# The reciprocal root of the norms moved from a GpSimd power to Newton steps on VectorE

### What does this kernel compute?

```python
def _layernorm(x, axis=-1, eps=1e-05):
    m = jnp.mean(x, axis=axis, keepdims=True)
    v = jnp.var(x, axis=axis, keepdims=True)
    return (x - m) / jnp.sqrt(v + eps)
...
    x = x + _L0_gnn_ref(_layernorm(x, axis=-1), ..., src, dst, edge_type_8)
    x = x + _L0_ffn_ref(_layernorm(x, axis=-1)[None], ...)[0]
    x = x + _L1_gnn_ref(_layernorm(x, axis=-1), ..., src, dst, edge_type_16)
    x = x + _L1_ffn_ref(_layernorm(x, axis=-1)[None], ...)[0]
```

### What does the change do?

Both sweeps' powers leave GpSimd's program, and with them the semaphores `varied` and `rooted`. DVE adds epsilon per column and then computes the reciprocal root itself by `inverse_root`: a guess from the bits of the number, a shift and a subtraction from a constant, and three Newton steps of three operations, with a wait on its own semaphore after each stage. In the first sweep this is twelve stages of two operations at the end of the turn (the epsilon add among them); in the second it is eleven single operations after window 2, directly ahead of the operation that applies the root. Behind each of GpSimd's turn loops stands one small multiplication, after a wait for the last sum.

```diff
--- before.py
+++ after.py
@@ -119,6 +119,8 @@
     m.wincol = sb("wincol", [EP, 1])
     m.rounds = sb("rounds", [1, 2], I32)
     m.zeros = sb("zeros", [P, 1])
+    m.half = sb("half", [P, 2])
+    m.past_ring = sb("past_ring", [P, 2])
     m.ps = ctx.enter_context(nc.psum_tensor("ps", [P, 8, 512], F32))
 
     def carve(whole, start, *shape):
@@ -730,6 +732,32 @@
         self.sync, self.gpsimd, self.tensor, self.scalar, self.vector = sync, gpsimd, tensor, scalar, vector
 
 
+def inverse_root(stage, v, m, columns):
+
+
+
+    bits = m.mv[:, :, 1].bitcast(I32)
+    guess, root = m.rstd[:, :].bitcast(I32), m.rstd
+    for k in columns:
+        stage(v.tensor_scalar(guess[:, k:k + 1], bits[:, k:k + 1], 1, None, ALU.logical_shift_right))
+    stage(None)
+    for k in columns:
+        stage(v.tensor_scalar(guess[:, k:k + 1], guess[:, k:k + 1], -1.0, float(0x5f3759df), ALU.mult, ALU.add))
+    stage(None)
+    for _ in range(3):
+        for k in columns:
+            y = root[:, k:k + 1]
+            stage(v.tensor_scalar(m.half[:, k:k + 1], y, m.mv[:, k, 1:2], y, ALU.mult, ALU.mult))
+        stage(None)
+        for k in columns:
+            stage(v.tensor_scalar(m.half[:, k:k + 1], m.half[:, k:k + 1], -0.5, 1.5, ALU.mult, ALU.add))
+        stage(None)
+        for k in columns:
+            y = root[:, k:k + 1]
+            stage(v.tensor_scalar(y, y, m.half[:, k:k + 1], None, ALU.mult))
+        stage(None)
+
+
 def second_weights(m, io):
     return [(m.wih, io["w_ihT"].rearrange("(c p) g -> p c g", p=P)),
             (m.whh, io["w_hhT"].rearrange("(c p) g -> p c g", p=P)[:, :, 0:2 * D]),
@@ -753,10 +781,10 @@
     def sem(name):
         return ctx.enter_context(nc.semaphore("f_" + name))
 
...
                          "keyed", "whn_in", "gh_task", "gh_out"))
@@ -818,7 +846,6 @@
         g.memset(m.zeros[:, :], 0.0).then_inc(setup, 1)
         s.start_gather(g)
         s.walk_gather(g)
-        has_var = Level(g, "f_has_var", 1)
 
         def turn(i, stages):
             sweep = stages[0]
@@ -828,16 +855,11 @@
                 if sweep:
                     s.gather_start(g, p)
                     s.gather_rows(g, 2 * p)
-                if p == 1 and (stages[2] or stages[5]):
-
-                    if isinstance(i, int) and i == NIT:
-                        g.wait_ge(s.summed, s.ring_free.reg)
-                    g.wait_ge(varied, has_var.reg)
-                    has_var.up()
-                    g.tensor_tensor(m.rstd[:, :], m.mv[:, :, 1], m.half_neg[:, :], ALU.pow).then_inc(rooted, 1)
                 if sweep:
                     s.gather_rows(g, 2 * p + 1)
-        turns(g, turn, 6, tail=1)
+        turns(g, turn, 0, tail=1)
+        g.wait_ge(s.summed, s.ring_free.reg)
+        g.tensor_tensor(m.past_ring[:, 0:1], m.half_neg[:, 0:1], m.half_neg[:, 0:1], ALU.mult)
 
     def tensor(pe):
         s.start_sums(pe)
@@ -1063,8 +1085,8 @@
         turns(act, turn, 6, tail=1)
 
     def vector(v):
...
             ("wtfree", 1), ("spr", 1), ("a2in", 1), ("ag", 2), ("l3", 1), ("xa_done", 1), ("xm_done", 1),
             ("sl", 0)))
         s.start_windows(v)
@@ -1163,9 +1185,6 @@
                 v.wait_ge(l3_task, l3.reg)
                 l3.up()
                 v.tensor_tensor(xm, xm, flat(m.ps[:, L3, 2 * P:2 * P + D]), ALU.add).then_inc(x_mix, 1)
-            if norm_1 or norm_2:
-                v.wait_ge(rooted, root.reg)
-                root.up()
             if norm_1:
                 if not first(i, 4):
                     v.wait_ge(turned1, n1free.reg)
@@ -1188,6 +1207,12 @@
                 v.wait_ge(x_mix, xm_done.reg)
                 xm_done.up()
                 v.bn_stats(m.stats[:, 1, :], m.x[:, one(i - 5), :]).then_inc(st_step, 1)
+            def stage(ins):
+                if ins:
+                    ins.then_inc(root_step, 1)
+                else:
+                    v.wait_ge(root_step, rs.reg)
+                    rs.up(2)
             if agg or mix:
                 sl.up(agg + mix)
                 v.wait_ge(st_step, sl.reg)
@@ -1196,7 +1221,10 @@
                     if (agg, mix)[k]:
                         v.bn_aggr(m.mv[:, k, :], m.stats[:, k, :]).then_inc(st_step, 1)
                 v.wait_ge(st_step, sl.reg)
-                v.tensor_scalar(m.mv[:, :, 1], m.mv[:, :, 1], EPS, None, ALU.add).then_inc(varied, 1)
+                for k in range(2):
+                    stage(v.tensor_scalar(m.mv[:, k, 1:2], m.mv[:, k, 1:2], EPS, None, ALU.add))
+                stage(None)
+                inverse_root(stage, v, m, (0, 1))
         for k in range(2):
             s.one_hots(v, 0, k)
         turns(v, turn, 6, tail=1)
@@ -1217,11 +1245,11 @@
     def sem(name):
         return ctx.enter_context(nc.semaphore("c_" + name))
 
...
     s, loaded, stored = m.sweep1, m.weights_in, m.rows_stored
@@ -1259,26 +1287,20 @@
         s.start_gather(g)
         g.wait_ge(m.h_stored, 16 * NB)
         s.walk_gather(g)
-        has_var = Level(g, "c_has_var", 1)
 
         def turn(i, stages):
-            sweep, root = stages[0], stages[2]
+            sweep = stages[0]
             for p in range(2):
                 if p == 1 and last_sweep(i):
                     sweep = False
                 if sweep:
                     s.gather_start(g, p)
                     s.gather_rows(g, 2 * p)
-                if p == 1 and root:
-
-                    if isinstance(i, int) and i == NIT:
-                        g.wait_ge(s.summed, s.ring_free.reg)
-                    g.wait_ge(varied, has_var.reg)
-                    has_var.up()
-                    g.tensor_tensor(rstd, mv[:, 1:2], half_neg, ALU.pow).then_inc(rooted, 1)
                 if sweep:
                     s.gather_rows(g, 2 * p + 1)
-        turns(g, turn, 4, tail=1)
+        turns(g, turn, 0, tail=1)
+        g.wait_ge(s.summed, s.ring_free.reg)
+        g.tensor_tensor(m.past_ring[:, 1:2], m.half_neg[:, 0:1], m.half_neg[:, 0:1], ALU.mult)
 
     def tensor(pe):
         s.start_sums(pe)
@@ -1457,9 +1479,9 @@
         v.tensor_tensor(m.brz, m.bih[:, 0:4], m.bhh[:, 0:4], ALU.add).then_inc(gate_step, 1)
         v.wait_ge(gate_step, 1)
         v.tensor_scalar(m.brz, m.brz, 0.5, None, ALU.mult).then_inc(brz_ready, 1)
-        (xt, xs, lg, rl, rzr, nt, gs, th, ms, root, kp, ghi) = (Level(v, "c_v" + n, k) for n, k in (
+        (xt, xs, lg, rl, rzr, nt, gs, th, ms, rs, kp, ghi) = (Level(v, "c_v" + n, k) for n, k in (
             ("xt", 1), ("xs", 1), ("lg", 1), ("rl", 1), ("rzr", 1), ("nt", 1), ("gs", 2), ("th", 1),
-            ("ms", 1), ("root", 1), ("kp", 1), ("ghi", 16)))
+            ("ms", 1), ("rs", 1), ("kp", 1), ("ghi", 16)))
 
         def turn(i, stages):
             sweep, cell, back, hid, logit = stages
@@ -1496,7 +1518,7 @@
                 v.bn_aggr(mv, stats).then_inc(x_step, 1)
                 v.wait_ge(x_step, xs.reg)
                 xs.up()
-                v.tensor_scalar(mv[:, 1:2], mv[:, 1:2], EPS, None, ALU.add).then_inc(varied, 1)
+                v.tensor_scalar(mv[:, 1:2], mv[:, 1:2], EPS, None, ALU.add).then_inc(root_step, 1)
             if sweep:
                 s.add(v, 1, low)
             if more:
@@ -1507,8 +1529,14 @@
                 if not first(i, 4):
                     v.wait_ge(h_turned, kp.reg)
                     kp.up()
-                v.wait_ge(rooted, root.reg)
-                root.up()
+                def stage(ins):
+                    if ins:
+                        ins.then_inc(root_step, 1)
+                    else:
+                        v.wait_ge(root_step, rs.reg)
+                        rs.up()
+                stage(None)
+                inverse_root(stage, v, m, [0])
                 v.tensor_scalar(hn.rearrange("p (o d) -> p o d", o=1), m.x[:, one(i - 3), :], mv[:, 0:1], rstd,
                                 ALU.subtract, ALU.mult).then_inc(normed, 1)
             if cell:
```

More of the change, by code:

```diff
@@ L754, in sem @@
         return ctx.enter_context(nc.semaphore("f_" + name))
-    (loaded, setup, copied, agg_half, x_agg, x_mix, st_step, varied, rooted, norm1, norm2, turned1, turned2, in_tT, in_hT, logit_task,
+    (loaded, setup, copied, agg_half, x_agg, x_mix, st_step, root_step, norm1, norm2, turned1, turned2, in_tT, in_hT, logit_task,
      l1_task, a1_done, l2_task, a2_done, g_step, exped, wt_task, wt_done, spread, weighted, l3_task,
      keyed, whn_in, gh_task, gh_out) = (
-        sem(s) for s in ("loaded", "setup", "copied", "agg_half", "x_agg", "x_mix", "st_step", "varied", "rooted", "norm1", "norm2",
+        sem(s) for s in ("loaded", "setup", "copied", "agg_half", "x_agg", "x_mix", "st_step", "root_step", "norm1", "norm2",
                          "turned1", "turned2", "in_tT", "in_hT", "logit_task", "l1_task", "a1_done", "l2_task",
@@ L1065, in vector @@
     def vector(v):
-        (root, n1free, n2free, st, lg, gs, e1, e2, wtfree, spr, a2in, ag, l3, xa_done, xm_done, sl) = (Level(v, "f_v" + n, k) for n, k in (
```

(9 more changed lines are left out.)

### What does the profiler show before the change?

How to read it: one execution, slowest core, us unless ns; L and a number is a source line. 1 busy time by engine, 2 the same in 40 slices (tenths; PEclk the granted TensorE clock), 3 DMA queues, 4 the chain that set the end, 5 groups by cost and what they waited for, 6 DMA issues and landing times.

```text
span 1412.6 us, 27212 instructions
## 1 busy us (share of the span) xinstructions
PE 1220.7 (86%) x8404; PEld 1063.7 (75%) x8404; DVE 570.3 (40%) x2008; ACT 359.2 (25%) x979; POOL 886.6 (63%) x935
## 2 busy tenths in 40 slices
PE   4367788888988898878888999999999999669996
PEld 4245677767776777757788999999999999558886
DVE  6334455555445555341233344443443443332221
ACT  8001222222223222350012222222222223302221
POOL 2677777777777776017767777777777770014442
PEclk9567899999899999985678999999999999859999
DMA  8421122222222222133333444444444442475552
GB/s 253 124 53 51 50 56 66 65 56 63 64 56 65 65 57 58 35 116 97 106 86 110 137 135 131 142 128 136 145 123 138 145 124 74 136 263 183 182 187 91
DMA packets 94027, 153.64 MB, mean 109 GB/s; under 512 B 33377, under 2 KB 64556, under 8 KB 93840
## 3 DMA queue, kind: packets, MB, share of 16 engines
q0 software_dynamic: 37504, 102.29, 25.0%
q1 hardware_dynamic: 56464, 50.61, 11.3%
HBM read 123.66 MB, written 28.77 MB: 108 GB/s over the span
## 4 chain that ended last, share of the span: by engine, by line
PE 42%; POOL 24%; issue 14%; DMA 9%; DVE 5%; ACT 1%; DVEq 1%; POOLq 0%; ACTq 0%; SPq 0%
POOL work L517 12%; POOL region L517 11%; PE ps L1741 8%; DMA region<-h_table,src_now 5%; PE ps L856 4%; PE ps L1351 3%; PE ps L551 3%; DMA work<-g_table,src_now 3%; PE ps L1354 3%; PE ps L544 2%; PE ps L930 2%; PE ps L1727 2%; PE ps L873 2%; PE ps L1375 2%; PE ps L1296 2%
## 5 line engine op out<-in xcount | busy, mean ns | idle before, releaser
L517 POOL DMA_INDIRECT region<-h_table,src_now x392 | 392.9, 1002 | 122.9 <-issue 122.9
L517 POOL DMA_INDIRECT work<-g_table,src_now x392 | 384.6, 981 | 119.1 <-issue 112.9
L551 PE MATMUL ps<-region 128*128 128x48 f32 x1568 | 223.4, 291 | 28.6 <-DMA region<-h_table,src_now 27.0
L544 PE MATMUL ps<-work 128*128 128x128 f32 x784 | 156.0, 322 | 102.4 <-DMA work<-g_table,src_now 75.7
L551 PEld LDWEIGHTS ps<-region 128*128 128x128 f32 x1568 | 208.9, 208 | 41.2 <-DMA region<-h_table,src_now 32.3
L544 PEld LDWEIGHTS ps<-work 128*128 128x128 f32 x784 | 114.4, 206 | 142.8 <-DMA work<-g_table,src_now 93.8
L647 DVE TENSOR_TENSOR region<-region,ps 128x128 f32 x392 | 112.8, 288 | 220.5 <-PE ps L544 155.8
L856 PE MATMUL ps<-work 128*128 128x256 f32 x400 | 115.1, 439 | 2.5 <-ACT work L994 2.5
L1741 PE MATMUL ps<-region,work 128*128 x512 | 116.5, 381 | 0.0
L653 DVE TENSOR_TENSOR region<-region,ps 128x96 f32 x98 | 24.9, 255 | 203.8 <-PE ps L556 198.3
L1741 PEld LDWEIGHTS ps<-region,work 128*128 128x128 f32 x512 | 95.6, 192 | 11.9
(11 more groups left out here) (237 smaller groups left out, 1707.4 us busy)
## 6 DMA issues: line engine op xcount, KB each, us to landing
rows<-work SPq DMA_DIRECT2D x25, 512.0 KB
region<-in_Wd SPq DMA_DIRECT2D x8, 1024.0 KB, 11.8
work<-g_table,src_now POOLq DMA_INDIRECT x392, 2.5
region<-h_table,src_now POOLq DMA_INDIRECT x392, 2.8
work<-in_xT SPq DMA_DIRECT2D x5, 640.0 KB, 9.2
h_table<-work SPq DMA_DIRECT2D x25, 128.0 KB, 1.8
gh_table<-edges SPq DMA_DIRECT2D x25, 128.0 KB, 2.2
region<-gh_table SPq DMA_DIRECT2D x25, 128.0 KB
```

The lines of the kernel that those rows point to most:

```text
L517: g.indirect_dma_start(self.ring[:, j, :], None, self.table, bass.IndirectOffsetOnAxis(ap=self.m.src_now[:, j:j + 1], axis=0)).then_inc(se ...
L544: mm = pe.matmul(m.ps[:, k % 2, (j % SG) * P:(j % SG + 1) * P], self.ring[:, j, :], m.hot0[:, j % (2 * SG), :], start=True, stop=True)
L551: pe.matmul(m.ps[:, k % 2, c * GWIN:(c + 1) * GWIN], self.ring[:, j, c * P:(c + 1) * P], m.hot1[:, j, :], start=(j % SG == 0), stop=(j % S ...
```

### How fast was the old version?

| | |
|---|---|
| time, median of 3 runs | 1417.46 us (1415.96 to 1418.96) |
| time of the profiled execution | 1415.01 us |
| its span | 1412.6 us |
| busy over the span | PE 86%, PEld 75%, DVE 40%, ACT 25%, POOL 63% |
| first sweep, 150 to 550 us, per 100 us | PE 86.96 to 88.49, DVE 50.93 to 51.67, POOL 77.34 to 77.80 busy; PE clock 0.93 to 0.97 |
| second sweep, 850 to 1150 us, per 100 us | PE 98.65 to 98.78, DVE 38.67 to 42.62, POOL 76.08 to 76.32 busy; PE clock 1.00 |
| power of the first sweep, L837 | 28 times, mean 774 ns |
| power of the second sweep, L1278 | 25 times, mean 557 ns |
| gathers, L517 | 392 a sweep, mean 981 and 1002 ns, 0.3 us idle before each in a steady turn |

### Did it help?

The kernel now needs 7.4% more time.

The kernel with the change takes 1519.82 us (median of four, 1519.16 to 1521.14) against 1416.71 us before (median of four): ratio 1.0741, 95% interval 1.0695 to 1.0787. It is slower by 103 us. The profiled execution has a span of 1517.4 us, before 1412.6.

What follows compares the result with a forecast made beforehand. GpSimd's gathers were taken to pace both sweeps, with TensorE becoming the second sweep's limit. GpSimd's gain of -14, second sweep +12 and drains +11 us made +9 us: 1426 us, range 1405 to 1442.

Steps and rivals of the forecast that it cites:

- GpSimd's gain: Without the power among its gathers, GpSimd saves 14 us in the first sweep; TensorE gets back 0.5 us a second-sweep turn.
- the chain hides in the first sweep: Twelve stages, estimated 4 us, at the end of DVE's first-sweep turn should hide in longer waits for TensorE.
- The second sweep: 3.0 us of chain before the normalising operation, 2.3 us of room; TensorE becomes the limit: +12 us over some 16 turns.
- The drains: After the sweeps nothing hides the chain: +2 us a turn for four turns, 1 us in three, +11 us in all.
- the load on DVE: Rival in the experiments: 919 more DVE instructions cost time wherever they stand; with the chain moved, 1490 to 1520 us.
- the gathers: Rival in the experiments: earlier gathers themselves disturb the sweeps; without the root, above 1417 us, up to 1520 us.
- a cost in proportion: Rival in the experiments: cost follows DVE's added work; one Newton step keeps about 5/11 of 103 us, 1455 to 1470 us.

### Why was the prediction wrong?

Forecast was 1426 us, from +9 us by a sum of three terms; measured was +103 us. The direction was right, the size was not.

**The cause.** The change puts a chain of eleven dependent small DVE stages, 4.7 us in a first-sweep turn and 3.6 us in a second-sweep turn, where TensorE soon needs what DVE produces behind it. TensorE stands still for up to 3.4 us (first sweep) and 1.7 us (second), and its clock falls from 2.4 to 1.2 GHz with these waits. With the same three Newton steps moved to a place where DVE had waited anyway, the kernel took 1405.2 us against 1411.7 before, ratio 0.996; with the root left out altogether, 1376.2 us. The chain in its place is what costs. In the first sweep most of the cost comes by way of the clock: first to last gather took 503.2 us without a chain, 545.0 with it, and 509.4 with the chain in place and matmuls whose results nothing reads put into TensorE's wait, which kept the clock up (one run).

**Right: GpSimd's gain.** Removing the power was said to save 14 us in the first sweep and 0.5 us a turn in the second. Without any root, first to last gather of the first sweep took 503.2 us against 517.5, 14.3 less, and a second-sweep turn 20.69 us against 21.35, 0.66 less, with TensorE busy 150.00 of 150 us. That gain is real, and the chain buries it. That the first sweep's 14 us came out so closely is in part luck: with the power gone and the chain moved, that sweep took 494.2 us, 23.3 less than before, so what GpSimd's gain is worth depends on what else the turn waits for.

**The step that failed: "the chain hides in the first sweep".** The argument added up all of DVE's waits in a turn (about 8 us) and held them against a chain of 4 us. But the waits stand behind the operation that matters. At the end of DVE's turn the chain delays the next turn's first four window adds and the one-hot after them, and TensorE's third sum needs that one-hot. The room on that path was what the chain could use, and not the sum of DVE's waits. In the kernel before, the one-hot was finished at 324.17 us and the third sum started at 329.01, 4.8 us later:

```profile
323.49 0.68 DVE L617 TENSOR_TENSOR work<-iota,key 128x512 f32<-128x512 f32 x1
...
329.01 0.94 PE L544 MATMUL ps<-work 128*128 128x128 f32 x6
```

Epsilon add and chain take 5.0 us, and TensorE itself would have come earlier, since in that time it had waited for gathers that now arrive sooner. What it had waited before was spread (75.7 us over 114 waits for gathers, the longest 1.9 us); with the chain it came in one piece behind the one-hot (88.7 us over 22 waits). In an early turn that piece was 2.24 us, still in place of waits that would have been there anyway: the turn took 20.0 us. In later turns it was 3.44 us, TensorE's clock went to 0.50 until well into the next stretch, and the turn became 23.89 us; why the piece grew from the one to the other was not tried. The sweep came out 27.5 us longer where 14 us less was forecast. By itself this step missed little: with the clock kept up, the chain in its place cost 6.2 us (509.4 against 503.2 without it), and the sweep was still 8.1 us shorter than before.

**The missing term, the largest of the first sweep: the clock.** The sum had no clock in it. With ten junk matmuls (nothing reads their results) put into TensorE's wait, and the chain untouched, the clock stayed at 1.00 and the first sweep's turn fell from 23.89 to 21.45 us, its gathers from 545.0 to 509.4 us in all. So 2.4 us a turn, 35.6 us of the sweep, was the slow clock. It is found again in the matmuls behind the wait: the third sum took 2.07 us against 1.16 with the clock up, the aggregation 3.46 against 1.89, 2.5 us together. TensorE's idle time was not made by the slow clock: with the clock up it was as long (2.50 us of junk and 1.01 of waiting). The slow matmuls lengthen the turn because DVE waits for them: its addition of the aggregate waited 2.35 us for TensorE, and with the clock up not at all; behind it on DVE stand the norms, the chain and the one-hot for which TensorE waits. The page "TensorE: Matmul & The Clock Gate" of the Trainium skill, section "HAM oscillation — how this bites in real kernels", describes a clock that falls again in every pass of a loop, for a kernel in which waits for DMA data recur. The trace agrees in that the clock fell at the same place in every one of the last thirteen turns, here with a wait for a one-hot of DVE. Why the turns of both sweeps have the same length, 23.89 us, wasn't tried.

**The second sweep: right place, sizes too small.** It was foreseen that the chain stands in front of the normalised block, that TensorE becomes the limit and waits; +0.3 to +1.2 us a turn was forecast, +2.5 came. Two sizes were off. The chain was taken as 11 stages of 0.27 us, 3.0 us, from an operation without per-partition operands; in the trace such a stage is 0.28 us, but the one with two of them is 0.40 and the one with one 0.34, so that it is 3.6 us. Before, 2.3 us lay between the end of the normalising operation and the transposes that need it; against that room the chain is 1.3 us too long, not 0.7; that TensorE, no longer held by gathers, comes up to 0.66 us sooner would make the rest of the wait (this part is argued). And the waits are 1.8 us for the block plus 0.9 us for a copy of ScalarE, which is held up behind a tanh that waits for DVE's gate operations, themselves pushed back by the chain; the forecast had 1 us and some tenths. In the changed kernel the second of these is hardly seen, as TensorE spends the time on sixteen matmuls at half clock, 3.09 us where they took 1.91. With junk matmuls in the wait there, turns at full clock took 23.4 us, so that in this sweep the clock's own share is small, about 0.5 us of a turn. The sweep as a whole got longer all the same (584.2 us against 568.1), as in six of its later turns the clock fell for 7 to 10 us and the turn took 26.5 to 28.2; why is open.

**The drains: +11 us forecast, +44.8 measured.** Only the added latency of a few turns was counted. In the drain after the first sweep the mean clock went from 0.96 to 0.81 while DVE's work rose from 30.9 to 58.7 us. With one Newton step instead of three both drains were back at 75.1 and 248.1 us (74.1 and 246.6 before), and with the three steps moved within the turn they still cost 93.3 and 258.6. So it is the chain's length that counts there more than its place; how the 28.9 us of the first drain divide between its latency and the clock was not separated.

**What ruled out the rivals.** Not the load on DVE: with the same operations at other places DVE was busier still, 139.96 of 200 us of the first sweep against 120.55, and the sweeps' steady turns were 20.0 to 20.8 us in the execution that was traced, the fastest of ten. Not the gathers: without the power and without the chain all of it became faster. And not a cost in proportion: with one Newton step (5 of 11 stages) the kernel took 1391.0 us in one run, 20.7 less than before, instead of keeping 5/11 of the loss.

### What carries over to other kernels?

Before work is moved onto an engine that looks idle, find what other engines wait for behind the place where it goes, and use the slack of that one dependency; waits that come later in the engine's program are no room for it. Where TensorE's waits recur in each turn, look at its granted clock around them: a wait of 3.4 us cost 2.4 us again in slow matmuls. Here the place was worth some 110 us (1.074 of the kernel before against 0.996), and the arithmetic in its other place cost only the drains, so try the same operations at the engine's existing waits before judging the arithmetic.

### What did the runs show of the hardware that was not expected?

- A small DVE operation on 128x1 elements took 0.15 us with constants only, 0.21 us with one per-partition operand and 0.27 us with two; a dependent one started 0.28, 0.34 and 0.40 us after it. The Trainium skill, page "VectorE: DVE Perf Modes", section "Rules for kernel authors", advises for chained operations to keep their number low. The runs agree, 1391.0 us with one Newton step against 1519.8 with three; but the number of dependent stages counts more than that of operations: eleven stages took 3.6 us with one operation each and 4.7 us with two.
- The clock's fall is no gradual cost: in an early first-sweep turn TensorE waited 2.24 us at a clock of 1.00 throughout and the turn took 20.0 us; with the wait at 3.44 us all later turns had a stretch at 0.50 and took 23.89. The length of the wait does not decide alone: in the second sweep, waits of 1.74 us had the clock fall in every turn.
- Junk matmuls in a wait can hold the clock (first sweep: 1.00 from 152 to 564 us) or fail to: in the second sweep it fell in some turns all the same, and for 7 to 10 us at a time.
